# Products that nobody reads, put on TensorE into its waits between the stages of a four-layer kernel

### What is the reference?

```python
x = x + attn0(layernorm(x), ctx)        # 8 heads of 64
x = x + ffn0(layernorm(x))              # 8 experts, top 2, capacity 1024, relu, biases
x = x + attn1(layernorm(x), ctx)        # 16 heads of 64
x = x + ffn1(layernorm(x))              # 8 experts, top 2, gelu, biases
x = x + attn2(layernorm(x), ctx)        # one head of 128, biases
x = x + ffn2(layernorm(x))              # 8 experts, top 1, silu(a) * g
x = x + attn3(ctx, layernorm(x), mask)  # 2 heads, keys of ctx and of x
x = x + ffn3(layernorm(x))              # dense, silu(gate) * up

logits = xt @ wg                        # the router of ffn0, as an example
scores = softmax(logits); topv, topi = top_k(scores, K)
y = relu(disp @ w1 + b1) @ w2 + b2
out = sum(gate[..., None] * y[topi, pos_c])
```

### Which lines change?

A helper `keep_busy` issues plain 128x128 by 128x512 float32 products of two constant tiles into a bank of PSUM; nothing reads them and nothing waits for them. It is called four times at the start of the third attention and twelve times at the start of the fourth, once before and once after the transposes in each step of every front, twelve times before the bias loop of layer 1 and once in each of its steps, and seven times before the first transposes of the sorted tiles in layers 0 and 2. Those seven wait for a new semaphore, which GpSimd raises when all but the last six scatters are issued.

```diff
+        self.nearly = sem("nearly")
...
+        def keep_busy(pe, place, count, columns=BANK):
+
+            for _ in range(count):
+                pe.matmul(bank[place][:, 0:columns], ident[:, :], first[:, 0:columns], start=True, stop=True)
...
             phase_start(pe, PH2)
             pe.wait_ge(loads.l2, 16 * 5)
+            keep_busy(pe, 7, 4)
...
             phase_start(pe, PH3X)
+            keep_busy(pe, 6, 12)
             pe.wait_ge(s.zeroed, 2)
...
             def front(n, u):
+                keep_busy(pe, 4, 1)
                 if within(n, 0, NG - 1):
                     turn(n + 1, 1 - u)
+                keep_busy(pe, 4, 1)
                 if f.ranks:
...
             if f.biased:
+                keep_busy(pe, 4, 12)
                 def bias(n, u):
+                    keep_busy(pe, 4, 1)
                     if within(n, 0, NG):
...
                                             tokens[:, b, :], None).then_inc(loads.scattered, 16)
+                    if c == f.ranks * NB - 7:
+                        pool.sem_inc(const.nearly, 1)
...
+            pe.wait_ge(const.nearly, 1 + f.layer // 2)
+            keep_busy(pe, 7, 7)
             turn(0, 0)
...
+            pe.wait_ge(const.nearly, 1 + f.layer // 2)
+            keep_busy(pe, 0, 7)
             turn(0, 0)
```

### What did one profiled run look like?

One profiled execution on the slowest core, in us unless ns is written; L12 is line 12 of the kernel. 1 busy time (PEld: TensorE's weight loads), 2 busy tenths in 40 slices (PEclk: granted clock), 3 DMA queues, 4 the chain that ended last, 5 costly groups with the idle time before them and its releaser, 6 DMA issues.

```text
span 1609.1 us, 26695 instructions
## 1 busy us (share of the span) xinstructions
PE 1296.7 (81%) x7807; PEld 1033.0 (64%) x7808; DVE 868.6 (54%) x2396; ACT 700.6 (44%) x1677; POOL 408.4 (25%) x577
## 2 busy tenths in 40 slices
PE   7999952629997999999996899887319994787488
PEld 6999851416776999999986566555206662565346
DVE  4888765310103777777776376657402323776543
ACT  4666621214443666666662234343103332666331
POOL 1111025770003333333312000022250004665200
PEclk9999956558998999999996599977559996999679
DMA  8200010122321000000004000000021110000001
GB/s 204 86 0 0 0 40 26 40 102 83 108 85 30 14 12 11 13 13 11 11 4 164 0 9 7 3 1 24 11 90 53 41 41 23 16 15 7 1 14 39
DMA packets 56611, 58.56 MB, mean 36 GB/s; under 512 B 12673, under 2 KB 46513, under 8 KB 55409
## 3 DMA queue, kind: packets, MB, share of 16 engines
q1 hardware_dynamic: 50411, 45.26, 9.3%
q0 software_dynamic: 6144, 12.60, 2.7%
HBM read 35.98 MB, written 21.86 MB: 36 GB/s over the span
## 4 chain that ended last, share of the span: by engine, by line
PE 65%; DVE 12%; POOL 8%; issue 6%; ACT 4%; DMA 2%; DVEq 1%; POOLq 1%; SPq 0%; ACTq 0%
PE banks L375 13%; PE banks L483 7%; PE banks L498 6%; POOL slots_x L1674 5%; PE banks L1495 5%; PE banks L1956 4%; PE banks L1838 4%; PE banks L1848 4%; PE banks L1503 4%; PE banks L524 3%; PE banks L510 3%; PE banks L1974 2%; PE banks L1352 2%; ACT sb_raw L1141 1%; DVE sb_X L2087 1%
## 5 line engine op out<-in xcount | busy, mean ns | idle before, releaser
L375 PE MATMUL banks<-sb_ctxT,sb_fold 96*128 (+1 forms) x1536 | 250.3, 299 | 9.6 <-POOLq L285 9.0
L375 PEld LDWEIGHTS banks<-sb_ctxT,sb_fold 96*128 96x128 f32 x1536 | 217.0, 194 | 10.7 <-POOLq L285 9.2
L483 PE MATMUL banks<-sb_work 128*128 128x128 f32 x960 | 136.0, 278 | 2.0 <-issue 1.8
L317 POOL TENSOR_TENSOR sb_ve<-sb_mv,sb_epss 128x1 f32<-128x1 f32 (+1 forms) x104 | 20.6, 198 | 453.3 <-DVE sb_mv L312 453.3
L579 ACT COPY sb_work<-banks 128x256 f32<-128x256 f32 (+1 forms) x160 | 78.2, 489 | 106.2 <-PE banks L510 103.5
L483 PEld LDWEIGHTS banks<-sb_work 128*128 128x128 f32 x960 | 119.9, 191 | 4.8 <-issue 2.1
L1503 PEld LDWEIGHTS banks<-sb_w,sb_hid 128*128 128x128 f32 x704 | 88.7, 192 | 40.3 <-issue 26.3
L1674 POOL DMA_INDIRECT slots_x<-sb_xall,sb_raw x96 | 93.2, 970 | 82.5 <-DVE sb_raw L1753 29.4
L1495 PE MATMUL banks<-sb_xall,sb_w 128*128 (+1 forms) x224 | 111.5, 617 | 2.1 <-DVE sb_X L2060 1.2
L2087 DVE SCALAR_TENSOR_TENSOR sb_X<-banks,sb_gates,sb_X 128x128 f32 (+1 forms) x256 | 82.4, 349 | 43.7 <-PE banks L1503 29.2
L674 DVE TENSOR_REDUCE sb_top<-banks 128x6 f32<-128x462 f32 (+1 forms) x160 | 85.7, 535 | 35.1 <-PE banks L498 35.0
(11 more groups left out here) (247 smaller groups left out, 2701.6 us busy)
## 6 DMA issues: line engine op xcount, KB each, us to landing
slots_x<-sb_w SPq DMA_DIRECT2D x4, 1024.0 KB, 13.5
sb_w<-in_L_w SPq DMA_DIRECT2D x16, 256.0 KB, 3.1
sb_score<-slots_x SPq DMA_DIRECT2D x16, 256.0 KB, 2.7
slots_y<-sb_silu SPq DMA_DIRECT2D x16, 256.0 KB, 2.3
sb_raw<-in_L_w SPq DMA_DIRECT2D x1, 4096.0 KB, 14.2
sb_score<-slots_x SPq DMA_DIRECT2D x39, 64.0 KB, 1.8
slots_y<-sb_silu SPq DMA_DIRECT2D x39, 64.0 KB, 1.5
sb_fold<-in_L_w SPq DMA_DIRECT2D x1, 2048.0 KB, 19.0
```

Source lines behind the costliest of these rows:

```text
L375: ins = pe.matmul(dst[:, 2 * i * S2:2 * (i + 1) * S2], fold_w[:, (h + i) * P:(h + i + 1) * P], ctxT[:, ds(first_seq * S2, 2 * S2)], start= ...
L483: ins = pe.matmul(bank[7][:, 0:D], probsT[:, i * P:(i + 1) * P], vals[:, i * P:(i + 1) * P], start=(i == 0), stop=(i == a.wide // P - 1))
```

### How fast was the old version?

| | before |
|---|---|
| time, median of 3 | 1610.32 us |
| profiled execution | 1611.05 us, span 1609.1 us |
| mean granted TensorE clock | 0.864 |
| TensorE matmul busy | 1296.7 us, 81% |
| VectorE busy | 868.6 us, 54% |
| chain that ended last, TensorE | 65% |
| chain that ended last, GpSimd | 8% |
| third attention, starts of rounds 1, 2, 3 and 4 on TensorE | 1045.39, 1054.48, 1063.60, 1070.40 |
| fourth attention, wait of TensorE before its first transposes | 16.52 us |
| last scatter issued and first transposes of its tiles, layer 0 | 356.21, 364.07 |
| the same, layer 2 | 1196.54, 1200.63 |

### What was expected?

It took TensorE at half of its full clock to set the pace where the change acts. Its terms, +10 - 1 - 6 - 4 - 2 - 1.5 = -4.5 us, gave 1605.5 us, range 1597 to 1619.

### Did it help?

About level: a run takes 0.36% more time than it did.

The changed kernel takes 1616.21 us (median of 7, 1614.70 to 1617.45) against 1609.73 us before in the same sessions: a ratio of 1.0036, 95% interval 1.0026 to 1.0045, some 6 us slower. The profiled execution took 1616.24 us, span 1614.2 us. The mean granted clock rose from 0.864 to 0.913, and TensorE's matmul time from 1296.7 to 1361.1 us.

The account below looks back on a forecast made before the run.

Parts of the forecast that it names:

- the three router fronts: Fronts of layers 0, 1 and 2: a step goes from 2.6 to 3.1 us at full clock; +3.5 us each, +10 in all.
- the last front: Fourth front: products fit VectorE's pace, +2 us; first up products behind it no longer at half clock, 3 back; -1.
- The strongest way to slower: Three fronts stay at half clock as router products keep activity low: +25 us each, about 1685 us; slower overall 0.23.
- Its milder form: One front late to rise to full clock, about 1615 us; slower overall 0.23.
- Layer 1: Twelve products fill 10.3 us of idle; bias steps 2.9 to about 2.5 us, first expert products 3.78 to 1.9; -6 us.
- Third attention: Four products start while the clock is still high; first two rounds go from 9.1 to about 6.8 us; -4 us.
- Fourth attention: Start of the fourth attention with its added products: -2 us, given without a working.
- Experts of layer 2: Products at the tail of the scatters in layer 2: -1.5 us, with about 2.7 us of idle remaining.
- between the first front and the second: Tail of the scatters in layer 0: some 6 us idle remain and the clock is down again; 0.

### Why was the prediction wrong?

**The main cause.** The forecast was 1605.5 us, faster; the kernel became 0.36% slower, 1616.21 against 1609.73 us. What made it slower are the two products in each step of the fronts, the openings of the four feed-forward phases, where TensorE transposes eight groups of tokens and, in layers 0 to 2, multiplies them with the router. Put alone into the kernel before, they made it 0.55% slower (1619.70 against 1610.29 us); the change without them was 0.33% faster than before (1605.70 us). Their mechanism is plain issue time: with the clock at 1.00 a step needs 0.94 + 0.44 + 0.86 + 0.81 = 3.05 us of TensorE with no gap (product, transposes, product, router), where it took 2.6 us before. With one product per step in place of two a step needs 2.19 us, and the kernel took 1597.44 us, 0.8% faster than before. The forecast had this cost nearly right; it became a loss because the gains that were to outweigh it did not come.

**What bounds the fronts: right.** The forecast named TensorE at half clock. It expected the clock to rise after one or two steps, each of the three router fronts to grow by 3.5 us, 10 in all, and the last front to come out at -1 with the layer behind it. Measured in the traces: +3.1, +3.2 and +3.1 us, 9.4 in all, and +1.8 - 3.1 = -1.3 us. The strongest way to slower, fronts that stay at half clock (1685 us), did not come about. Its milder form, 1615 us by one front late to rise, came near the time but not by the way: in all three router fronts the clock rose some 3 us after the beginning.

**The step that failed: the gains set against the fronts.** At four handoffs, the points where TensorE passes from a wait to the next stage, the forecast expected 6 + 4 + 2 + 1.5 = 13.5 us. By the traces they brought 3.3 us in all, and the change without the fronts' products, which passes the same handoffs without that cost, was only 4.6 us faster than before. The mechanism, a stage that begins at full clock, was right in the first two and its size too large; in the other two no gain came.

- Layer 1, forecast -6, measured -3.9. The bias loop gave 5.0 us (26.9 to 21.9, at a clock of 1.00), a little more than the forecast 4; its nine steps had taken 3.0 us each, not the 2.9 that the forecast read. But the twelve products, 10.8 us by the forecast's own price, were put into a wait of 10.3, and end 0.8 us after it, and the first expert products still took 3.78 us instead of the expected 1.9. The clock went down at the handoff (0.59 from 916 to 920): it was 1.00 until 916.7 us, when the loop's last products ended, and 0.50 in the idle 1.2 us that follow. In four other runs with the same loop the same products took 2.81 to 3.77 us, so none kept the clock over the handoff. The experts behind them took 0.3 us more than before.
- Third attention, forecast -4, measured -3.0. The first round fell from 9.1 to 6.8 us as expected; in the second the clock fell behind a wait of 2.1 us (0.58 from 1056 to 1060) and it took 8.4 us.
- Fourth attention, forecast -2 without a working, measured +0.2. The twelve products began at half clock, took 12.1 us and ended 1.5 us after the transposes could have begun; the rest of the stage took 1.3 us less than before, while TensorE waits 4.7 us for VectorE behind them. The +0.2 is not clear of chance: from the last group of up products of layer 2 to the end of the attention it took 192.0 to 194.5 us in five traces with these products and 192.0 and 193.2 in two without.
- Experts of layer 2, forecast -1.5, measured +3.4. The idle left behind the products was to be 2.7 us and was 16.9 us. The seven products wait for a semaphore, which is raised in GpSimd's program behind the 26th scatter of 32, but it came at 1177.6 us, when by the trace only 14 had begun; the products ended at 1186.6 and the first tile came at 1203.5, at half clock. Even with the semaphore raised later and the products stretched until 2.0 us before the tile, and the first two up products down from 3.78 to 1.98 us each, the experts of the layer took 128.4 us, 0.8 more than before: the load of the third tile ends last, TensorE waits 4.5 us for it, and behind the wait the clock is down again and that tile's up products take 3.01 us instead of 1.98. The 3.4 us themselves are not settled. This stage took 127.6 to 131.0 us in seven traces with and without such products, and before was the shortest of them; the clock's later rise in the change (17.1 us after the first transposes against 9.8) explains them in part at most, as a run in which it rose after 9.4 us took 129.0. Without the products at the ends of the scatters the kernel took 1614.58 us, which isn't clear of the change.

Summed: +9.4 - 1.3 - 3.3 = +4.8 us. With the 1.2 us that the profiled run lost ahead of the first front, where the change does nothing, and some 0.8 us gained between the first front and the second (forecast 0), this makes, but for rounding, the 5.1 us by which the two spans differ.

The Trainium skill, page "TensorE: Matmul & The Clock Gate", section "What's actually happening", states that the slow clock is the default, that activity releases it, and that the number of matmuls at the slow clock varies from run to run of one kernel. Of the first two the traces bear out a part. Behind 16.9 us of idle the first tile of layer 2 came at 0.50, and in the fronts the added products brought the clock to 1.00; but being busy was not enough, as before the change TensorE was busy for 8.00 of 8.00 us in a front (224 to 232) at 0.50. The spread of 2.81 to 3.78 us for the same first expert products of layer 1 is in line with the third, but it is one of different kernels, and no run here shows it for one kernel.

### What carries over to other kernels?

Work that is added to raise a clock is on the path as soon as the engine that it sits on has no idle left: compute the step at the *raised* clock with the added work in it, and compare it with the pace before. Here two products per step were too many by 0.45 us a step, and one, which raised the clock 3 to 12 us into a front, left about 0.3 us of gain in each step behind it (2.29 us against 2.6 in layer 1). Size the filling by the smallest amount that brings the clock up, and price a gain at a handoff only after asking which wait ends last behind it and how much idle is left between the filling and the work.

### What did the hardware show that was not expected?

GpSimd's semaphore runs ahead of its scatters: in the trace of the change, the source view of line 1689 gives the two increments, in layers 0 and 2:

```profile
L1689 POOLq EVENT_SEMAPHORE  x2: 17/17/17, 344.6 to 1177.6; - x2
```

The scatters behind which they stand in the program began at 352.5 and 1191.8 us, 8 and 14 us later; in layer 2 only 14 of the 26 had begun. Raised behind the last scatter instead, the semaphore of layer 2 came at 1183.8 us, 14 us before that scatter began. So such an increment did not tell which scatters had begun. That GpSimd's instructions are handed on ahead of their execution is the likely reading, and no run tests it.

In two stages of the kernel before, TensorE was busy and the clock stayed down: in the front of layer 0 (8.00 of 8.00 us from 224 to 232) and in the bias loop, which kept it busy for 7.95 of 8.00 us at a granted 0.50, with transposes of 128x8 blocks and products over 8 rows. The window of the kernel before:

```profile
896.00:904.00 8.00, 7.95 (x33) 5.41 (x33) 2.34 (x6) 1.73 (x3) 0.00 (x0) 0.50 0.00 0
```

With twelve 512-column products ahead of it and one in each step the same loop ran at 1.00.
